# Halves of four and four state rows, the decayed state added by TensorE for both, and a new order of VectorE's and TensorE's work in a recurrent step

### What is the reference?

```python
kn = k_t / (norm(k_t) + 1e-6)
retrieved = einsum('bnij,bnj->bni', S, kn)
delta = v_t - retrieved
S_upd = tanh(beta_t[..., None] * S + delta[..., :, None] * kn[..., None, :])
S_new = (1.0 - w) * S + w * S_upd          # w: router weight of the block
Sq = einsum('bnij,bj->bni', S_new, q_t)
block_out = Sq * (Sq * sigmoid(Sq))
out_t = einsum('bn,bnd->bd', softmax(logits_t), block_out)
# around it: x = x + LN(attn(LN(x))); x = x + LN(ffn(LN(x)))
# ffn: silu(x W1 s1) * (x W2 s2) -> gelu(. H1) -> gelu(. H2) -> . W3
```

### Which lines change?

The halves become four rows each (128 columns). TensorE adds the decayed state for both halves: `pre[1]` is now the bank X1 from column 0, opened by a matmul of its own, and VectorE's `add_decayed` is gone. VectorE's order in a step becomes product 0, retrieve 0, blend 1 of the step before, outer product 0, product 1, retrieve 1, outer product 1, blend 0, with four slots for glue where there were three. The wait for `bS` moves from VectorE's outer product to TensorE's add. TensorE's glue of a place is split in two parts, one behind each add, with new tables of what goes where. ScalarE does `keep(0)` after `squash(1)` of the step before, ahead of its glue, instead of at the end of the step before. In turns 0 to 3 one stand-in matmul fewer is issued a place.

```diff
-    ROWS = (3, 5)
+    ROWS = (4, 4)
...
-        pre = [state_like(A, 0, ROWS[0]), state_like(X1, cols_b, ROWS[1])]
-        U = [state_like(X0, 0, ROWS[0]), state_like(X1, 2 * cols_b, ROWS[1])]
-        outer = [pre[0], outer_b]
+        pre = [state_like(A, 0, ROWS[0]), state_like(X1, 0, ROWS[1])]
+        U = [state_like(X0, 0, ROWS[0]), state_like(X1, P, ROWS[1])]
...
 # ScalarE
-                    if p == 0:
+                    if p == 1:
                         copy_up(k - 3)
...
                         if v > 1:
                             squash(1, v - 1)
-                        else:
-                            keep(0, 0, 0)
+                        keep(0, k, p)
                     act_between(p, k)
                     if real(k):
                         squash(0, v)
                         keep(1, k, p)
-                        if v < T:
-                            keep(0, *divmod(v, CH))
...
 # VectorE
                         product(0, k, p)
-                        if g:
-                            add_decayed(g - 1)
-                        retrieve(0, k, p)
                     dve_between(p, 0, k)
                     if real(k):
-                        outer_product(0, g)
+                        retrieve(0, k, p)
                         if g:
                             blend(1, g - 1)
+                        outer_product(0, g)
+                        product(1, k, p)
                     dve_between(p, 1, k)
                     if real(k):
-                        product(1, k, p)
+                        retrieve(1, k, p)
                     dve_between(p, 2, k)
                     if real(k):
-                        retrieve(1, k, p)
+                        outer_product(1, g)
                         blend(0, g)
-                        outer_product(1, g)
+                    dve_between(p, 3, k)
...
 # TensorE
-            def add_decayed(g):
-                pe.wait_ge(outer_ready[0], g + 1)
-                nc.tensor.matmul(PS[:, A, 0:ROWS[0] * N], ident[:, :], bS[:, HALF[0]].rearrange("p i j -> p (i j)"), start=False,
-                                 stop=True, skip_group_check=True).then_inc(pre_ready[0], 1)
+            def add_decayed(h, g):
+                pe.wait_ge(bS_ready[h], g + 1)
+                pe.wait_ge(outer_ready[h], g + 1)
+                nc.tensor.matmul(PS[:, (A, X1)[h], 0:ROWS[h] * N], ident[:, :], bS[:, HALF[h]].rearrange("p i j -> p (i j)"),
+                                 start=False, stop=True, skip_group_check=True).then_inc(pre_ready[h], 1)
...
-            SUM_Q_AT = {0: (0, 3), 1: (3, 8), 2: (8, 13), 3: (13, 18), 4: (18, 22), 5: (22, 26), 6: (26, 29), 7: (29, 32)}
-            H1_AT = {6: (0, 3), 7: (3, 6), 8: (6, 11), 9: (11, 14), 10: (14, 16)}
-            H2_AT = {11: (0, 6), 12: (6, 11), 13: (11, 16)}
-            PROJECT_AT = {13: (0, 1), 14: (1, 4), 15: (4, 8)}
+            # (place, part): part 0 is behind the add of half 0, part 1 behind that of half 1
+            SUM_Q_AT = {(0, 1): (0, 5), (1, 0): (5, 6), (1, 1): (6, 11), (2, 0): (11, 12), (2, 1): (12, 17), (3, 0): (17, 18),
+                        (3, 1): (18, 23), (4, 0): (23, 24), (4, 1): (24, 27), (5, 0): (27, 28), (5, 1): (28, 32)}
+            H1_AT = {(6, 1): (0, 4), (7, 0): (4, 6), (7, 1): (6, 9), (8, 0): (9, 10), (8, 1): (10, 14), (9, 0): (14, 15),
+                     (9, 1): (15, 16)}
+            H2_AT = {(11, 0): (0, 2), (11, 1): (2, 7), (12, 0): (7, 9), (12, 1): (9, 13), (13, 0): (13, 15), (13, 1): (15, 16)}
+            PROJECT_AT = {(13, 1): (0, 4), (14, 1): (4, 6), (15, 0): (6, 8)}
...
                     if real(k):
-                        add_decayed(k * CH + p)
-                    pe_between(p, k)
+                        add_decayed(0, k * CH + p)
+                    pe_between(p, 0, k)
+                    if real(k):
+                        add_decayed(1, k * CH + p)
+                    pe_between(p, 1, k)
```

More of the change, by code:

```diff
@@ L150, in tile_of @@
             return PS[:, bank, i * P:(i + 1) * P]
-        cols_b = ROWS[1] * N
         def state_like(bank, first, rows):
             return PS[:, bank, first:first + rows * N].rearrange("p (i j) -> p i j", j=N)
-        outer_b = state_like(X1, 0, ROWS[1])
-        pre = [state_like(A, 0, ROWS[0]), state_like(X1, cols_b, ROWS[1])]
-        U = [state_like(X0, 0, ROWS[0]), state_like(X1, 2 * cols_b, ROWS[1])]
-        outer = [pre[0], outer_b]
+        pre = [state_like(A, 0, ROWS[0]), state_like(X1, 0, ROWS[1])]
+        U = [state_like(X0, 0, ROWS[0]), state_like(X1, P, ROWS[1])]
         wins = PS[:, X0, 3 * P:3 * P + NB]
@@ L806, in outer_product @@
                 dve.wait_ge(delta_ready[h], g + 1)
[L807 to L811, removed]
+                if g == 0:
+                    dve.wait_ge(bank_opened, 1 + h)
+                nc.vector.tensor_tensor(pre[h], delta[:, HALF[h]].unsqueeze(2).to_broadcast([P, ROWS[h], N]),
                                         kn_bank[c % 2][:, s].unsqueeze(1).to_broadcast([P, ROWS[h], N]), ALU.mult
                                         ).then_inc(outer_ready[h], 1)
-            def add_decayed(g):
-                dve.wait_ge(outer_ready[1], g + 1)
-                dve.wait_ge(bS_ready[1], g + 1)
-                nc.vector.tensor_tensor(pre[1], outer[1], bS[:, HALF[1]], ALU.add).then_inc(pre_ready[1], 1)
             def blend(h, g):
@@ L999, in dve_between @@
                         norm_shift(NORM_Y, c)
-                    if p == 6 and slot > 0:
+                    if p == 6 and slot in (1, 2):
                         norm_stats(NORM_X1, slot - 1, x1[:, c % X1R], x1_ready, c + 1)
@@ L1009, in dve_between @@
                     c = k - 4
-                    if p == 11 and slot < 2:
-                        norm_stats(NORM_O, slot, psO, o_psum, c + 1)
-                    if at == (11, 2):
+                    if p == 11 and slot in (1, 2):
+                        norm_stats(NORM_O, slot - 1, psO, o_psum, c + 1)
+                    if at == (11, 3):
                         norm_aggr(NORM_O, c)
@@ L1017, in dve_between @@
                     c = k + 3
-                    if p == 5 and slot > 0:
+                    if p == 5 and slot in (1, 2):
                         norm_stats(NORM_IN, slot - 1, x_in[:, c % XR], x_loaded[c % XR], (c // XR + 1) * 16)
@@ L1092, in _ @@
                         product(0, k, p)
-                        if g:
-                            add_decayed(g - 1)
-                        retrieve(0, k, p)
                     dve_between(p, 0, k)
                     if real(k):
-                        outer_product(0, g)
+                        retrieve(0, k, p)
                         if g:
                             blend(1, g - 1)
+                        outer_product(0, g)
+                        product(1, k, p)
                     dve_between(p, 1, k)
                     if real(k):
-                        product(1, k, p)
+                        retrieve(1, k, p)
                     dve_between(p, 2, k)
                     if real(k):
-                        retrieve(1, k, p)
+                        outer_product(1, g)
                         blend(0, g)
-                        outer_product(1, g)
+                    dve_between(p, 3, k)
                 if k == NC - 1:
-                    add_decayed(T - 1)
                     blend(1, T - 1)
@@ L1142, in transpose_x1n @@
                 nc.tensor.transpose(psT, x1n[:, :], ident[:, :]).then_inc(x1nT_psum, 1)
[L1144 to L1153, removed]
             def ups(c, k):
@@ L1277, in stand_in, with gates_part, pe_between @@
                     nc.tensor.matmul(tile_of(bank, i % MH), ident[:, :], ident[:, :], start=True, stop=True, skip_group_check=True)
-            def pe_between(p, k):
-                if p == 4:
+            def gates_part(c, m0, m1):
+                if m0 == 0:
+                    pe.wait_ge(x1nT_ready, c + 1)
+                    if c == 0:
+                        pe.wait_ge(w1_scaled, 2)
+                    else:
+                        pe.wait_ge(g2_ready, c)
+                for m in range(m0, m1):
+                    last = nc.tensor.matmul(tile_of(F, m), w1[:, m * P:(m + 1) * P], x1nT[:, :], start=(m == 0), stop=True,
+                                            skip_group_check=True)
+                if m1 == MH:
+                    last.then_inc(gate_psum, 1)
+            def pe_between(p, part, k):
+                at = (p, part)
+                if at == (4, 1):
                     if real(k + 2) or real(k + 1):
@@ L1286, in pe_between @@
                         transpose_xn(k + 2)
-                if real(k - 1) and p in SUM_Q_AT:
-                    sum_q(k - 1, *SUM_Q_AT[p])
                 if real(k + 2):
-                    if p == 5:
+                    if at == (5, 1):
                         project_in(k + 2)
-                    if p == 7:
+                    if at == (7, 1):
```

(31 more changed lines are left out.)

### Where does the old version spend its time?

The page is one execution under the profiler, slowest core; times in us unless marked ns, Lnnn a source line. Parts: engine busy times, 40 slices in busy tenths (PEclk is TensorE's granted clock), DMA queues, the critical chain, the costliest instruction groups (busy, mean ns, idle before and its releaser), DMA issues.

```text
span 1276.1 us, 29688 instructions
## 1 busy us (share of the span) xinstructions
PE 969.5 (76%) x7122; PEld 848.7 (67%) x7122; DVE 1205.9 (95%) x6183; ACT 861.6 (68%) x2792; POOL 1005.2 (79%) x2108
## 2 busy tenths in 40 slices
PE   5687777777777777777777777777777777777786
PEld 4576666666666666666666666666666666666676
DVE  5999999999999999999999999999999999999941
ACT  4676677777677777777777776777777777776631
POOL 4789888888888888888888888888888888877732
PEclk9999999999999999999999999999999999999999
DMA  2411111101111110111110111111011111101000
GB/s 65 152 33 30 32 34 36 23 19 36 34 35 36 36 21 20 36 34 34 36 32 21 24 35 34 35 36 26 22 29 36 33 35 34 22 19 31 5 8 7
DMA packets 163135, 41.60 MB, mean 33 GB/s; under 512 B 135312, under 2 KB 152976, under 8 KB 162960
## 3 DMA queue, kind: packets, MB, share of 16 engines
q1 hardware_dynamic: 162688, 39.67, 14.1%
q10 hardware_dynamic: 272, 0.03, 0.0%
HBM read 28.46 MB, written 9.11 MB: 29 GB/s over the span
## 4 chain that ended last, share of the span: by engine, by line
DVE 71%; issue 15%; ACT 9%; PE 2%; POOL 1%; DVEq 0%; DMA 0%; SPq 0%; ACTq 0%; POOLq 0%
DVE S L829 24%; DVE Pk L795 20%; DVE PS L819 10%; ACT PS L587 9%; DVE PS L811 5%; DVE delta L801 4%; DVE cst L854 2%; DVE gate_t L869 1%; DVE bo L846 1%; DVE shift L862 1%; PE PS L1170 1%; DVE cmv L858 1%; DVE usum_e L967 0%; DVE xpT L878 0%; DVE lgap_rec L937 0%
## 5 line engine op out<-in xcount | busy, mean ns | idle before, releaser
L454 POOL TENSOR_TENSOR bS<-S,vb_ring 128x96 f32<-128x96 f32 (+1 forms) x1024 | 417.6, 408 | 199.1 <-DVE S L829 197.2
L582 ACT ACTIVATE G<-S,r_ring 128x96 f32<-128x96 f32 (+1 forms) x1024 | 406.7, 397 | 77.8 <-DVE S L829 18.8
L587 ACT ACTIVATE PS<-PS 128x96 f32<-128x96 f32 (+1 forms) x1024 | 267.8, 262 | 273.6 <-DVE PS L819 134.6
L1119 PE MATMUL PS<-bS,ident 128*128 128x96 f32 x1024 | 236.6, 313 | 246.6 <-DVE PS L811 243.8
L1119 PEld LDWEIGHTS PS<-bS,ident 128*128 128x128 f32 x1024 | 152.8, 188 | 341.2 <-DVE PS L811 339.7
L445 POOL TENSOR_TENSOR Pq<-S,q_ring 128x256 f32<-128x256 f32 x512 | 377.6, 737 | 0.7 <-DVE S L829 0.7
L829 DVE SCALAR_TENSOR_TENSOR S<-PS,r_ring,G 128x96 f32<-128x96 f32 (+1 forms) x1024 | 351.4, 343 | 3.0 <-ACT PS L587 1.3
L1130 PE MATMUL PS<-Pq,ident 128*128 128x128 f32 x2048 | 280.4, 281 | 34.2 <-POOL Pq L445 34.2
L811 DVE TENSOR_TENSOR PS<-delta,PS 128x96 f32<-128x96 f32 (+1 forms) x1024 | 295.6, 289 | 4.2 <-POOL bS L454 1.5
L801 DVE TENSOR_REDUCE delta<-Pk 128x3 f32<-128x99 f32 (+1 forms) x1024 | 289.8, 283 | 1.4
L795 DVE TENSOR_TENSOR Pk<-S,PS 128x96 f32<-128x96 f32 (+1 forms) x1024 | 288.7, 282 | 2.5 <-POOL Pk L435 0.4
(11 more groups left out here) (102 smaller groups left out, 1147.7 us busy)
## 6 DMA issues: line engine op xcount, KB each, us to landing
q_ring<-q_scratch SPq DMA_DIRECT2D x32, 256.0 KB
kn_ring<-kn_scratch SPq DMA_DIRECT2D x32, 256.0 KB, 2.9
vb_scratch<-vb_st SPq DMA_DIRECT2D x32, 128.0 KB, 4.7
vb_ring<-vb_scratch SPq DMA_DIRECT2D x32, 128.0 KB, 2.1
bo_own<-bo SPq DMA_DIRECT2D x256, 8.0 KB, 1.9
x_in<-x_dram SPq DMA_DIRECT2D x32, 64.0 KB
out_dram<-o_st SPq DMA_DIRECT2D x32, 64.0 KB
kn_scratch<-kn_st SPq DMA_DIRECT2D x126, 16.0 KB
```

Of the source, the lines that this page charges most:

```text
L454: nc.gpsimd.tensor_tensor(bS[:, HALF[h]], S[:, (g - 1) % SR, HALF[h]], vb_ring[:, c % 2, 1, HALF[h], s].unsqueeze(2).to_broadcast([P, ROWS ...
L582: nc.scalar.activation(G[:, HALF[h]], S[:, (g - 1) % SR, HALF[h]], ACT.Copy, scale=r_ring[:, c % 2, 1, s:s + 1]).then_inc(G_ready[h], 1)
L587: nc.scalar.activation(U[h], pre[h], ACT.Tanh).then_inc(U_ready[h], 1)
L1119: nc.tensor.matmul(PS[:, A, 0:ROWS[0] * N], ident[:, :], bS[:, HALF[0]].rearrange("p i j -> p (i j)"), start=False, stop=True, skip_group_ ...
```

### How long did it take before?

| what | value |
|---|---|
| time, median of 3 runs | 1277.8 us (1277.73 to 1277.85) |
| the profiled execution's own time | 1278.15 us |
| its span | 1276.1 us |
| blends (`S` of L829) | 1024 of them, first start at 24.5 us, last at 1220.5 us of the span |
| VectorE (DVE) busy | 1205.9 us, 95% |
| GpSimd (POOL) busy | 1005.2 us, 79% |
| TensorE (PE) busy | 969.5 us, 76% |
| ScalarE (ACT) busy | 861.6 us, 68% |
| granted TensorE clock, mean | 0.995 of full speed |

### What was predicted before the run?

The prediction took half 0's loop through TensorE, ScalarE and VectorE as the bound: 2.27 us plus 0.05 to 0.07 for TensorE's glue, 2.33 us a step against 2.34, 512 x 0.01 = 4 us less: 1273 us, range 1236 to 1306.

### What happened to the run time?

The edit cost 7.9% of the run time.

| | before | after |
|---|---|---|
| time, median | 1277.8 us | 1378.0 us (1376.7 to 1382.1) |
| ratio | | 1.0789 (95% interval 1.0766 to 1.0812) |
| span of the profiled execution | 1276.1 us | 1380.2 us |
| VectorE busy | 95% | 86% |
| TensorE busy | 76% | 85% |

What follows compares the result with a forecast made beforehand.

Steps and rivals of the forecast that it cites:

- terms for VectorE: VectorE's eight remaining instructions in a step, predicted to need about 2.1 us together.
- the trip of half 0: Half 0's loop from outer product through blend, product and retrieve to the next outer product: predicted longer loop, 2.27 us.
- TensorE's glue: Glue matmuls on TensorE, 0.26 us each, predicted to hold back adds by 0.05 to 0.07 us a step on average.
- VectorE's ninth instruction: The VectorE instruction the change removes from every step, predicted to occupy about 0.2 us of issue.
- outer product to blend: Part of half 0's loop through TensorE and ScalarE: 1.08 us before, estimated 1.18 us at 128 columns.
- Blend through product to sum: Part of half 0's loop on VectorE: blend to product 0.38 us, then to retrieve 0.31 us.
- Sum to outer product across blend 1: Part of half 0's loop on VectorE: retrieve to next outer product, half 1's blend between, predicted 0.40 us.
- The rival named as the strongest: TensorE's two adds and glue hold back both halves: step 2.40 us, 1308 us; no own chance, slower had 0.40.

### Why was the prediction wrong?

The prediction was 1273 us in a range of 1236 to 1306, almost no change; the kernel took 1378.0 us, 7.9% more than the 1277.8 before. Its sum had terms for VectorE, for the trip of half 0 and for TensorE's glue, and none for two things that the diff does: it moves a copy on ScalarE, and it puts a second wait ahead of TensorE's add. With both undone the kernel took 1284.9 us.

**The main cause is a line of the diff that the prediction put no price on.** The change moves ScalarE's copy of the up projection (`copy_up`) from place 0 of a turn to place 1. TensorE's first sums of q in a turn wait for that copy, because they reuse its PSUM bank, and in program order they stand ahead of the next add of half 0. In place 1 ScalarE reaches the copy only after `keep(0)` and the tanh of half 1, and that tanh needs TensorE's add of half 1: TensorE does the add, and then stands idle for the 1.24 us in which ScalarE does tanh, `keep(0)` and copy. With the copy put back alone the kernel took 1317.3 us: 60.7 of the 100.2 us, and still 11 us above the range. The same line moved alone in the kernel before cost 38.9 us (1316.3 us).

**Nearly half of that cost is TensorE's clock.** Behind the wait of 1.24 us the granted clock fell in 25 of 29 turns. In one of them it was 0.51 for 3.3 us, the five sums took 2.46 us instead of 1.35, and VectorE waited 2.67 us instead of 1.36. With the wait kept but four matmuls of no use put into it the clock stayed at 1.00 and the kernel took 1351.9 us, 26.1 us less. The remaining 34.6 us to the kernel with the copy back is the wait itself: 29 turns x 1.26 us (3.66 us less 2.40) = 37 us. The Trainium skill, "TensorE: Matmul & The Clock Gate", section "What's actually happening", says that the array's clock is either full or half, set by how busy TensorE has been; the 0.51 and 1.00 here agree.

**The second wait ahead of the add was passed over.** The prediction gave TensorE's add of 128 columns a longer trip, but nothing for being released later. The diff moves the wait for `bS` from VectorE to TensorE, in front of the wait for the outer product. With two waits one became an instruction of its own, 0.051 us long and 1024 times in the trace, and it was the wait for the outer product, which ends last. The weight load then started 0.117 us after the outer product instead of 0.054 (medians). This lies on the loop that sets the step. With the two lines swapped, on top of the copy put back, the kernel went from 1317.3 to 1284.9 us and the step from 2.40 to 2.34. The Trainium skill, "Perfetto Trace Analysis", section "Identifying Dependency Chains", says that an instruction which waits on several engines may get EventSemaphore instructions ahead of it; the trace agrees, with one for each of the 1024 adds.

**The loop was the right one, and 0.07 us too short.** The prediction said that without VectorE's ninth instruction the trip of half 0 through TensorE and ScalarE becomes the longer loop, 2.27 us, and that VectorE would then wait before blend 0. It does: VectorE's busy share fell from 95% to 86%, and when the swap of the waits took 0.063 us from the trip, it took 0.06 from the step. Without the two slips this loop takes 2.34 us. For outer product to blend the prediction took 1.18 us; it was 1.16 (1.23 with the late wait). Blend through product to sum it took as 0.69, and it was 0.72. Sum to outer product across blend 1 it took as 0.40, and it was 0.46, since a blend of 128 columns holds VectorE for 0.26 us and not for the 0.20 of the other instructions. The trace of the kernel before has 0.22 us for a blend of 96 columns ahead of an outer product, which would have told:

```profile
604.30 0.31 DVE L829 SCALAR_TENSOR_TENSOR S<-PS,r_ring,G 128x96 f32<-128x96 f32 x1
...
604.52 0.32 DVE L811 TENSOR_TENSOR PS<-delta,PS 128x160 f32<-128x160 f32 x1
```

**The term for TensorE's glue was not there.** The prediction added 0.05 to 0.07 us a step because five glue matmuls would hold back the next add of half 0. In the trace after, places 3 to 14 all take 2.40 to 2.41 us in the median, those with five behind the add of half 1 and those with three or four alike. The add and five matmuls need about 0.22 + 1.28 = 1.50 us, and the outer products left them 1.56 us. That the predicted sum of 2.33 us comes close to the 2.34 of the kernel without the two slips is luck: a loop 0.07 us short, and 0.06 for a delay that the trace doesn't show. (The gain of 0.01 us x 512 is 5 us, too, not 4.)

The rival named as the strongest was a step of 2.40 us and 1308 us, because both adds are held back by a TensorE nearly full. The step of 2.40 us came, but not for that reason: with all of TensorE's work kept and only its two waits swapped, it fell to 2.34.

**What the change was worth without the two slips.** With copy and wait order mended, the kernel took 1284.9 us, still 1.0058 of before (1.0037 to 1.0078). The saving of one VectorE instruction a step has become waiting: in a step of the mended kernel, blend 0 starts 0.31 us after outer product 1, where an outer product followed by something that is ready costs 0.20. Of the 7 us that are left over, about 4 lie in the last step of each turn, 32 of them, which takes 2.46 us on average instead of 2.35. VectorE's new order puts the first product of the next turn right behind blend 0, 0.48 us after its start where other steps have 0.39, and that product has more than one wait, one of them an instruction of its own of 0.050 us. In the kernel before it had that too, but an outer product stood in between, and the product started 0.23 us behind that as in any step. Neither a change of this nor a shorter loop was tried.

### What carries over to other kernels?

In a diff that moves much, price each line that moves an instruction between slots: ask which instruction of another in-order engine waits for it and what stands behind that one. Put the wait that ends last where the instruction itself carries it (in these kernels, the wait that is written first), and look for the EventSemaphore in the trace. If TensorE must wait on a path that counts, look at its granted clock behind the wait, not only at the wait.

### What did the runs show of the hardware that was not expected?

- A TensorE wait of 1.24 us, in a stretch where it was busy 0.10 of 1.30 us, was followed by the lower clock for over 3 us in 25 of 29 turns, and by full clock in four (at 633.5 us the clock was 1.00). With 0.34 us of idle time left the clock stayed at 1.00 from the first turn to 4 us before the end. The wait of 2.32 us, in the kernel before with the copy moved, was followed by the lower clock in only 17 of 29 turns: the length of the wait alone doesn't tell.
- Adding matmuls that nobody reads, four in each of those waits, took 26.1 us off the 1378.0.
- A second wait on a matmul costs 0.06 us if the one that ends last becomes the separate instruction. If it is the other, the weight load starts 0.054 us after the outer product, as with a single wait.
- The add of 96 columns and that of 128 both took 0.46 us from first start to end (603.42 and 639.45).
